# Shifted-window attention and a depthwise convolution: transposes, attention and projection moved one slot later, and PSUM banks reassigned

### What is the reference?

```python
# layer 0: group norm, then attention in windows of 7x7, shifted by 3, 6 heads of 32 channels
qkv = (xw @ qkv_w + qkv_b).reshape(B, NW, L, 3, NH, HD)      # xw: rolled, cut in 64 windows of 49 tokens
q, k, v = qkv[:, :, :, 0] * HD ** (-0.5), qkv[:, :, :, 1], qkv[:, :, :, 2]
attn = jnp.einsum('bwihd,bwjhd->bwhij', q, k) + bias[None, None] + mask[None, :, None]
attn = jax.nn.softmax(attn, axis=-1)
out = jnp.einsum('bwhij,bwjhd->bwihd', attn, v).reshape(B, NW, L, C) @ proj_w + proj_b
# layer 1: a 3x3 depthwise convolution
out = conv_general_dilated(x, w, (1, 1), 'SAME', feature_group_count=C) + b

x = x + layer0(group_norm(x))
x = x + layer1(group_norm(x))
```

### What was edited?

The transposes, the products with the values and the projection of a strip get one stage later: all three transposes and attention products of a strip now lie two slots after its queries and keys (`LAG_OUT`), its projection and residual three slots after (`LAG_PROJ`), and the convolution 12 slots. The transposed probabilities no longer have a bank; they are written into the score bank of the same head pair, once VectorE has read the new scores from it. The freed bank goes to queries, keys and values, which rotate over three, and the values get a third buffer in SBUF. The order of calls changes on all engines: on ScalarE the second pair of tap products moves from the start of a slot to behind the third copy of transposed probabilities, and on GpSimd all three scalings precede the low part of the tail tile. The group averages move to another score bank. Five small hunks, which only put bank names in place of others, are left out.

```diff
--- before.py
+++ after.py
@@ -32,7 +32,7 @@
 EPS = 1e-5
-LAG_STATS, LAG_NORM, LAG_SCORES, LAG_OUT, LAG_CONV, LAG_TAIL = -10, -1, 1, 2, 11, 12
+LAG_STATS, LAG_NORM, LAG_SCORES, LAG_OUT, LAG_PROJ, LAG_CONV, LAG_TAIL = -10, -1, 1, 2, 3, 12, 13
 UNITS = HEADS // 2
...
@@ -84,7 +84,7 @@
         kt = sb("kt", [TAIL, 2, TOK])
-        V = sb("V", [128, 2, PAIRS, CH])
+        V = sb("V", [128, 3, PAIRS, CH])
         sT = sb("sT", [128, UNITS, TOK])
...
@@ -148,7 +148,7 @@
-        psS, psT, psO, psR = bank("psS", 3), bank("psT"), bank("psO", 2), bank("psR", 2)
+        psS, psO, psR = bank("psS", 3), bank("psO", 2), bank("psR", 3)
         ST0 = 400
@@ -290,7 +290,7 @@
         def place(n, r, k):
-            return (5 * gidx(n, r) + k) % 2
+            return (5 * gidx(n, r) + k) % 3
         def gidx(n, r):
...
...
@@ -416,6 +416,7 @@
                 pe.wait_ge(biased, upto(3, g - 1, 3))
+                pe.wait_ge(pt_out, upto(3, g - 2, 3))
                 for w in range(WIN):
...
@@ -442,15 +443,11 @@
                 pe.wait_ge(probs, upto(3, g, u + 1))
-                if u:
-
-                    pe.wait_ge(pt_out, upto(3, g, u))
-                else:
-
-                    pe.wait_ge(pt_out, upto(3, g - 1, 3))
+
+                pe.wait_ge(biased, upto(3, g + 1, u + 1))
                 for pair in range(PAIRS):
                     c0 = (u * WIN + 2 * pair) * 64
-                    last = nc.tensor.transpose(psT[:, 0, pair * 128:pair * 128 + 128],
+                    last = nc.tensor.transpose(psS[:, u, pair * 128:pair * 128 + 128],
                                                P[:, r % 2, c0:c0 + 128], ident[:, :])
...
@@ -467,7 +464,7 @@
                         for w in range(2):
-                            last = mm(psO[o0:o0 + 32, w, c0:c0 + L], V[64 * w:64 * w + L, r % 2, pair, 32 * hd:32 * hd + 32],
+                            last = mm(psO[o0:o0 + 32, w, c0:c0 + L], V[64 * w:64 * w + L, g % 3, pair, 32 * hd:32 * hd + 32],
                                       PT[64 * w:64 * w + L, u, (2 * pair + top) * L:(2 * pair + top + 1) * L],
...
@@ -478,12 +475,10 @@
                     pe.wait_ge(low_t, upto(1, g, 1))
-                if j < 2:
-
-                    pe.wait_ge(v_out, upto(2, g - 1, j + 1))
+                if j == 0:
+                    pe.wait_ge(qk_out, upto(4, g - 1, 4))
                 else:
-
-                    pe.wait_ge(qk_out, upto(4, g, 1))
+                    pe.wait_ge(v_out, upto(2, g - 1, j))
                 mixed(psR[:, place(n, r, j), 0:WIN * WN], slice(128 * j, 128 * j + 128), even(xn[:, r % 2, :]),
...
@@ -496,7 +491,7 @@
             def values(n, r, i):
                 g = gidx(n, r)
-                pe.wait_ge(qk_out, upto(4, g, 2 * i + 2))
+                pe.wait_ge(qk_out, upto(4, g, i + 1))
                 for pr in range(2):
...
@@ -512,7 +507,7 @@
                 mixed(psO[:, tl, 0:TOK], slice(c0, c0 + 128), om[:, :], ots[:, :], True).then_inc(proj_done, 1)
-            def averages(k, n, i, s):
+            def averages(k, n, i, s, o):
                 src = t2[:, k, :] if i else mv[:, k, :, 0]
@@ -520,18 +515,21 @@
                 if live(*s):
-                    pe.wait_ge(biased, upto(3, gidx(*s), 1))
+                    pe.wait_ge(biased, upto(3, gidx(*s), 3))
+                if i and live(*o):
+
+                    pe.wait_ge(pt_out, upto(3, gidx(*o), 3))
                 for tl in range(2):
                     c0 = ST0 + 8 * k + 4 * i + tl
-                    o = psS[:, 0, c0:c0 + 1]
-                    mm(o, G[:, 0, 128 * tl:128 * tl + 128], src[:, 0:1], start=True, stop=False)
-                    last = mm(o, G[:, 1, 128 * tl:128 * tl + 128], src[:, 1:2], start=False, stop=True)
+                    p = psS[:, 2, c0:c0 + 1]
+                    mm(p, G[:, 0, 128 * tl:128 * tl + 128], src[:, 0:1], start=True, stop=False)
+                    last = mm(p, G[:, 1, 128 * tl:128 * tl + 128], src[:, 1:2], start=False, stop=True)
                 last.then_inc(gn_pe[k], 1)
             def slot(n, r):
-                s, o, b = stage(n, r, LAG_SCORES), stage(n, r, LAG_OUT), (n, r)
+                s, o, e, b = stage(n, r, LAG_SCORES), stage(n, r, LAG_OUT), stage(n, r, LAG_PROJ), (n, r)
                 a1, a2 = stage(n, r, LAG_STATS + 1), stage(n, r, LAG_STATS + 2)
-                o1, o2 = stage(n, r, LAG_OUT + 1), stage(n, r, LAG_OUT + 2)
+                e1, e2 = stage(n, r, LAG_PROJ + 1), stage(n, r, LAG_PROJ + 2)
                 if (n, r) == (-1, STRIPS - 1):
...
@@ -539,49 +537,52 @@
                     pe.wait_ge(bias_ready, 2)
-                if (n, r) == (0, LAG_SCORES):
+                if (n, r) == (0, LAG_OUT):
                     pe.wait_ge(p_clear, 1)
...
                     pe.wait_ge(gn[0], upto(GN_DVE[0], a2[0], 8, IMAGES - 1))
-                if closes(*o2):
-
-                    pe.wait_ge(gn[1], upto(GN_DVE[1], o2[0], 9, IMAGES - 1))
+                if closes(*e2):
+
+                    pe.wait_ge(gn[1], upto(GN_DVE[1], e2[0], 9, IMAGES - 1))
                 if live(*s):
                     scores(*s)
-                if live(*o):
-                    transpose_probs(*o, 2)
+                if live(*e):
+                    project(*e, 0)
+                    project(*e, 1)
                 if live(*b):
...
                 if live(*o):
-                    attend(*o, 2)
+                    transpose_probs(*o, 0)
                 if live(*b):
                     qk(*b, 1)
-                if closes(*o1):
-                    averages(1, o1[0], 0, s)
+                if live(*o):
+                    attend(*o, 0)
+                    transpose_probs(*o, 1)
+                if closes(*e1):
+                    averages(1, e1[0], 0, s, o)
                 if closes(*a1):
-                    averages(0, a1[0], 0, s)
+                    averages(0, a1[0], 0, s, o)
                 if live(*b):
...
                 if live(*o):
-                    project(*o, 0)
-                    project(*o, 1)
-                if live(*s):
-                    transpose_probs(*s, 0)
+                    attend(*o, 1)
+                    if closes(*e1):
+                        pe.wait_ge(gn[1], upto(GN_DVE[1], e1[0], 6, IMAGES - 1))
+                    if closes(*a1):
+                        pe.wait_ge(gn[0], upto(GN_DVE[0], a1[0], 5, IMAGES - 1))
+                    transpose_probs(*o, 2)
                 if live(*b):
                     values(*b, 0)
-                if closes(*o1):
-                    averages(1, o1[0], 1, s)
+                if live(*o):
+                    attend(*o, 2)
+                if closes(*e1):
+                    averages(1, e1[0], 1, s, o)
                 if closes(*a1):
-                    averages(0, a1[0], 1, s)
-                if live(*s):
-                    attend(*s, 0)
-                    transpose_probs(*s, 1)
+                    averages(0, a1[0], 1, s, o)
                 if live(*b):
                     values(*b, 1)
-                if live(*s):
-                    attend(*s, 1)
             schedule(slot)
@@ -677,8 +678,8 @@
                 if i == 0:
-                    act.wait_ge(av_done, upto(3, g - 2, 3))
-                A(V[:, r % 2, 2 * i:2 * i + 2, :].rearrange("p a c -> p (a c)"), psR[:, place(n, r, 3 + i), 0:2 * CH],
+                    act.wait_ge(av_done, upto(3, g - 3, 3))
+                A(V[:, g % 3, 2 * i:2 * i + 2, :].rearrange("p a c -> p (a c)"), psR[:, place(n, r, 3 + i), 0:2 * CH],
                   ACT.Copy).then_inc(v_out, 1)
             def exponentials(n, r, u):
@@ -695,7 +696,7 @@
                     act.wait_ge(av_done, upto(3, g - 1, 3))
-                src = psT[:, 0, :].rearrange("p (s i) -> p s i", i=64)[:, :, 0:L]
+                src = psS[:, u, :].rearrange("p (s i) -> p s i", i=64)[:, :, 0:L]
                 A(PT[:, u, :].rearrange("p (s i) -> p s i", i=L), src, ACT.Copy).then_inc(pt_out, 1)
             def evacuate_o(n, r, tl):
@@ -755,44 +756,44 @@
                 cm, cn = stage(n, r, LAG_CONV), stage(n, r, LAG_CONV - 1)
+                if live(*m):
+                    normalise(*m, 0)
+                    normalise(*m, 1)
                 if streamed(*c, TAIL_DRAIN):
                     products(*c, c[1] % 2 * 2 + 0)
-                    products(*c, c[1] % 2 * 2 + 1)
-                if live(*o):
-                    evacuate_pt(*o, 2)
+                if live(*s):
+                    exponentials(*s, 0)
                 if live(*b):
...
                 if live(*s):
-                    exponentials(*s, 0)
+                    exponentials(*s, 1)
+                if live(*o):
+                    evacuate_pt(*o, 0)
+                if live(*b):
+                    evacuate_qk(*b, 1)
+                if live(*s):
+                    exponentials(*s, 2)
+                if live(*o):
+                    evacuate_pt(*o, 1)
+                if streamed(*cm, MAIN_DRAIN) and cm[1] == 0:
```

(118 more changed lines are left out.)

### Where does the old version spend its time?

One profiled execution on the slowest core, in us unless ns is written; L12 is line 12 of the kernel. 1 busy time (PEld: TensorE's weight loads), 2 busy tenths in 40 slices (PEclk: granted clock), 3 DMA queues, 4 the chain that ended last, 5 costly groups with the idle time before them and its releaser, 6 DMA issues. The chain is left out here.

```text
span 1127.7 us, 36996 instructions; the slowest of 8 cores (1107.1 to 1127.7 us)
## 1 busy us (share of the span) xinstructions
PE 927.1 (82%) x15696; PEld 719.5 (64%) x15696; DVE 904.0 (80%) x1784; ACT 733.3 (65%) x1404; POOL 793.3 (70%) x725
## 2 busy tenths in 40 slices
PE   2699998888879887889878988788878899789563
PEld 1577876666666665666666667666656667667332
DVE  3366778879986898778888799878988788888898
ACT  1466666767586665767767675776767677677442
POOL 0444545978587786877768786887868787697664
PEclk9999999999998898989999899998999999899767
DMA  7300020000130003000030000300000000000002
GB/s 195 111 3 2 3 87 3 25 17 23 33 100 10 24 25 102 22 25 11 24 108 25 16 24 11 108 25 25 25 17 22 16 19 25 22 25 24 25 20 87
DMA packets 13700, 42.73 MB, mean 38 GB/s; under 512 B 2400, under 2 KB 7008, under 8 KB 12640
## 3 DMA queue, kind: packets, MB, share of 16 engines
q1 hardware_dynamic: 11936, 39.00, 10.4%
q10 hardware_dynamic: 1600, 1.37, 0.5%
HBM read 20.64 MB, written 19.73 MB: 36 GB/s over the span
## 5 line engine op out<-in xcount | busy, mean ns | idle before, releaser
L880 POOL TENSOR_TENSOR yt<-yt,prod 128x448 f32<-128x448 f32 (+1 forms) x240 | 316.0, 1317 | 24.7 <-ACT prod L745 5.2
L1165 DVE SCALAR_TENSOR_TENSOR ym<-x1m,weff,ym 128x784 f32<-128x784 f32 (+1 forms) x248 | 305.8, 1234 | 14.7 <-ACT ym L721 11.7
L858 POOL TENSOR_TENSOR P<-P,rc 128x392 f32<-128x392 f32 x192 | 208.3, 1089 | 70.8 <-DVE rc L1001 62.9
L851 POOL TENSOR_TENSOR sT<-sT,mx 128x392 f32<-128x392 f32 x192 | 167.0, 874 | 106.9 <-DVE mx L987 106.9
L453 PE MATMUL psT<-ident,P 128*128 128x128 f32 x768 | 132.5, 298 | 90.2 <-POOL P L858 88.9
L699 ACT ACTIVATE PT<-psT 128x392 f32<-128x392 f32 x192 | 95.5, 497 | 170.9 <-PE psT L453 168.6
L390 PE MATMUL psR<-xn,wm 128*128 128x400 f32 x384 | 188.4, 575 | 8.2 <-DVE bpc L951 8.0
L453 PEld LDWEIGHTS psT<-ident,P 128*128 128x128 f32 x768 | 86.6, 147 | 117.2 <-POOL P L858 111.4
L745 ACT ACTIVATE prod<-x1t,weff 128x448 f32<-128x448 f32 (+1 forms) x240 | 135.1, 629 | 28.0 <-POOL yt L880 28.0
L390 PE MATMUL psO<-om,wm 128*128 128x392 f32 x256 | 113.1, 525 | 37.1 <-DVE ots L1008 37.1
L390 PE MATMUL psR<-xts,wth 128*128 128x400 f32 x192 | 138.4, 721 | 0.0
(11 more groups left out here) (109 smaller groups left out, 1802.2 us busy)
## 6 DMA issues: line engine op xcount, KB each, us to landing
Xm<-in_x SPq DMA_DIRECT2D x7, 1568.0 KB, 7.9
out<-ym SPq DMA_DIRECT2D x24, 392.0 KB, 2.4
Xt<-in_x SPq DMA_DIRECT2D x16, 392.0 KB, 10.1
out<-yt SPq DMA_DIRECT2D x23, 224.0 KB, 2.1
out<-ym SPq DMA_DIRECT2D x7, 420.0 KB, 2.7
Xm<-in_x SPq DMA_DIRECT2D x2, 784.0 KB, 12.1
out<-yt SPq DMA_DIRECT2D x7, 140.0 KB, 2.5
out<-Xm SPq DMA_DIRECT2D x2, 224.0 KB, 2.7
```

Of the source, the lines that this page charges most:

```text
L851: TT(v, v, per_window(mx[:, u, :]), ALU.subtract).then_inc(centred, 1)
L858: TT(v, v, per_window(rc[:, u, :]), ALU.mult).then_inc(probs, 1)
L880: TT(acc, acc, product(q, i), ALU.add).then_inc(conv_p, 1)
L1165: v_.scalar_tensor_tensor(out=y, in0=v, scalar=weff[:, n % 2, 0, tap:tap + 1], in1=y, op0=ALU.mult, op1=ALU.add).then_inc(conv_m, 1)
```

### How long did it take before?

| | before |
|---|---|
| time, median of 3 runs | 1133.49 us (1125.22 to 1154.68) |
| the profiled execution: time, span of its slowest core | 1129.68 us, 1127.7 us |
| spans of the 8 cores | 1107.1 to 1127.7 us |
| TensorE matmuls | 927.1 us busy (82%), 15696 instructions |
| VectorE | 904.0 us busy (80%) |
| ScalarE | 733.3 us busy (65%) |
| GpSimd | 793.3 us busy (70%) |
| mean granted TensorE clock, slowest core | 0.934 of full speed |
| mean DMA traffic | 38 GB/s |

### Did it help?

The edit cost 3.2% of the run time.

The changed kernel takes 1166.3 us (median of 4 runs, 1165.4 to 1168.4). The kernel before took 1132.5 us beside it; the ratio is 1.0323 with a 95% interval of 1.0271 to 1.0376. So it is 3.2% slower, where 1090 us was forecast.

What follows compares the result with a forecast made beforehand. No engine was taken to be full with the convolution running; the softmax chain through four engines, ending inside its scores' slot, set the pace. 1133 - 50 (waiting removed) + 7 (later end) = 1090 us, 80% range 1050 to 1135 us.

Steps and rivals of the forecast that it cites:

- the change gives both chains most of a slot more: Softmax chain and attention output's low part get most of a slot more without added work; up to 126 us waiting goes.
- the loop named as the strongest way to a slower kernel: ScalarE's late second products and GpSimd's two 1317 ns additions become the pace; one addition exposed in 54 slots, about 1211 us.
- Slower by over 2%: Whole kernel: the outcome of a time over 2% longer than the kernel before, given a chance of 0.12.
- I count 40%, 50 us: Share of TensorE's up to 126 us of waiting expected as gain, nearly 1 us in each of 54 convolution slots.
- Everything ends one slot later: End of the kernel: one more slot without attention, about four taps of 1234 ns and some reductions, about 7 us.
- The clock could add a little: Possible extra gain, unsized: the clock was 1.00 before the convolution ran and 0.91 with it running.
- TensorE as the next limit: Convolution slots of 16.2 us: TensorE's own work of 14.2 us, VectorE's of 13.0, keeps the full 126 us from going.

### Why was the prediction wrong?

The kernel became 3.2% slower, 1166.3 us, because of where two calls were put, not because of the later stages themselves: VectorE's call for the low part of the attention output, and ScalarE's for the second pair of tap products of the convolution. With these two calls moved, and the stages and banks as the change has them, it took 1100.7 us, a ratio of 0.976 to the kernel before (0.973 to 0.979). A slot below is the time from the queries of one strip to those of the next.

- **The first cause, and the step that failed: "the change gives both chains most of a slot more".** Of the softmax chain it was half true: TensorE's wait for scaled probabilities, 88.9 us before, is gone from the list, but TensorE now waits 53.0 us, before 3.5, for the copies of the transposed probabilities, which are made and read within one slot. Of the attention output it was false. The change put VectorE's low part last in its slot, behind the end of the group norm, the padding and the fourth tap, and the projection right behind the next scores on TensorE. TensorE's wait there rose from 37.1 to 90.5 us, and once in each image it stood still for 6.8 us in a slot of 23.5 us. With the low part alone taken ahead of the group norm's end, the wait was 17.0 us and the time 1139.5 us, 26.8 us less (22 by the ratios to the kernel before).
- **The second cause: the loop named as the strongest way to a slower kernel.** "Slower by over 2%" was given a chance of 0.12 in all, and the loop happened. ScalarE made the second pair of tap products only behind the third copy of transposes, and GpSimd's wait for them rose from 5.2 to 164.5 us. It was priced at one exposed addition in each of 54 slots, 71 us; with that pair alone put back to the start of the slot, the time was 1144.9 us, 21.4 us less, and the slots of 14.8 us became 14.0 and 14.1. With the low part earlier in both kernels the same move gave 38.8 us (1139.5 to 1100.7). So the mechanism was right, and its size was 0.30 to 0.55 of that price. It doesn't explain the loss by itself: with this call moved, the kernel was still 1.8% slower than the kernel before.
- **"I count 40%, 50 us"** was the term that took the rest. In the kernel as written, nothing of the removed wait reached the end: the two waits of TensorE that were to shrink, 88.9 and 37.1 us, gave way to 53.0 us for the copies and 90.5 us for the low part, and one image took 136.6 us instead of 132.4. With the two calls moved an image took 127.5 us, and with the group averages also read later 125.8 us; the whole kernel then took 1091.6 us, 3.0% less than the kernel before (interval 2.7 to 3.3%). So a gain near the 3.8% that was forecast was there to be had, and was lost to the order of calls. That kernel is another than the one forecast, and its nearness to 1090 us doesn't bear out the 40%, which came from no row.
- **"Everything ends one slot later", 7 us,** held: from the queries of the last strip to the end the change cost 5.5 us (103.3 against 97.7).
- **"The clock could add a little"** did not happen: the mean granted clock of the slowest core was 0.930 after and 0.934 before. It fell where TensorE had stood still: in the 4.26 us behind the stop of 6.8 us it was 0.50.
- **TensorE as the next limit.** Its own work in a slot with convolution was put at 14.2 us. Slots of 14.0 us did come, with both calls moved, but the fuller engine there is VectorE, whose work was put at 13.0 us a slot. In that kernel it was busy 15.12 of 15.58 us, 13.91 of 14.31 and 14.84 of 15.30 in the three slots ahead of the one with the padding, where TensorE was busy 13.41, 12.14 and 12.80; in the slot with the padding VectorE was busy 16.71 of 19.06 us, TensorE 16.07. The first and the last of these windows:

```profile
634.95:650.53 15.58, 13.41 (x244) 10.36 (x243) 15.12 (x25) 11.39 (x24) 13.01 (x13) 1.00 0.05 17
...
680.14:699.20 19.06, 16.07 (x260) 12.54 (x258) 16.71 (x47) 10.37 (x23) 11.97 (x13) 0.96 0.28 78
```

What could have been read ahead: the diff puts `o_lows`, the low part, behind `pads`, and VectorE's padding stands between two instructions that TensorE needs. The sum spoke of a wait by its total and not of the slot in which the longest instruction list stands ahead of it.

### What carries over to other kernels?

Moving a stage one slot later gives its chain a slot only if its last call stands early in its engine's slot and its reader late in its own; a call put last inherits all that sometimes stands ahead of it, and the slot that matters is the rare one, with the group norm and the padding in it. When a change to an order of calls loses, mark slots by one instruction that occurs once in each and compare them one by one: 23.5 against 19.4 us in one slot and 14.8 against 13.5 in another were two causes, and each went with its own move (19.7 and 14.0). Test suspected causes together as well as alone: the low part and the products gave 26.8 and 21.4 us alone and 65.6 us together, and the read of the averages gave nothing measurable alone and 6 to 10 us with the products earlier.

### What did the runs show of the hardware?

A stop of TensorE cost more than its own length. The eight matmuls of the projection right behind the stop of 6.8 us took 4.26 us (599.20 to 603.46 us) at a granted clock of 0.50, the lower of the two levels, 1.2 GHz; with the low part earlier, where the wait ahead of them was 0.58 us, they took 2.27 us (581.93 to 584.20) at 1.00. The Trainium skill, "TensorE: Matmul & The Clock Gate", section "What's actually happening", says that the array's clock falls to 1.2 GHz when the engine has been idle; by that rule the second figure at half the clock would be about 4.5 us, an estimate, and the trace, with 4.26, roughly agrees. The window of these matmuls in the changed kernel:

```profile
599.20:603.46 4.26, 4.26 (x9) 3.00 (x10) 2.61 (x5) 0.54 (x1) 2.77 (x4) 0.50 0.25 101
```

With the low part earlier the stop in the padding is shorter, 2.6 us, and the clock falls behind it all the same. The matmuls, the stop, and two windows behind it:

```profile
581.93:584.20 2.27, 2.27 (x9) 1.47 (x9) 2.09 (x7) 0.12 (x1) 1.96 (x3) 1.00 0.00 0
585.50:588.03 2.53, 0.00 (x1) 0.03 (x1) 2.40 (x9) 0.27 (x1) 0.00 (x0) 1.00 0.00 0
588.03:589.90 1.87, 1.87 (x8) 1.31 (x8) 1.83 (x4) 0.40 (x1) 1.11 (x2) 0.71 0.61 239
589.90:595.30 5.40, 4.28 (x42) 2.61 (x40) 2.69 (x7) 3.91 (x8) 3.69 (x5) 0.50 0.00 0
```

VectorE's and GpSimd's instructions took longer side by side. In the changed kernel a tap of VectorE took 1.49 us (590.28) and a scaling of GpSimd 1.64 us (590.85) where they overlapped, and 1.09 us (597.37) and 0.85 us (593.21) where no tap and no scaling ran beside the other. VectorE's 248 taps took 1252 ns each in the changed kernel and 1355 with the products earlier, 26 us more in all, which is nearly all of what VectorE's busy time rose by, from 907.9 to 934.6 us. These are readings of the traces; no run isolates the cause.
